# Fetching three sequences' sums and unscaled attention rows one group earlier on SyncE's queue

## The chip, the cores and the metric

The kernel runs on one core of a Trainium2 chip. The metric is the device time of one execution of the whole program in microseconds (us); lower is better. Engines are named as in the profile: PE (TensorE), DVE (VectorE), ACT (ScalarE), POOL (GpSimd) and SP (SyncE). SP does no arithmetic here: it waits on semaphores and issues DMAs, one after the other, in the order of the program.

## What is computed

The reference is a four-layer block on `x` of shape (4, 1024, 128): attention A (with low-rank updates folded into its weights), a mixture of 8 experts with the top 2 of each token, attention B (with a latent key/value projection), and the same experts again. Each layer is added to `x` after a layer norm. Cut to what the change touches:

```python
x = x + _L0_attn_a_ref(_layernorm(x), ...)      # 16 heads of 8, 4 sequences of 1024
x = x + _L0_ffn_ref(_layernorm(x), router, w1, w2)
x = x + _L0_attn_b_ref(_layernorm(x), ...)
x = x + _L0_ffn_ref(_layernorm(x), router, w1, w2)

# in both attentions
attn = softmax(where(causal, q @ k.T / sqrt(8), -inf))
ctx = attn @ v                                   # per head
return ctx.reshape(B, S, 128) @ Wo (+ bias)
```

## The kernel before

The program is a row of stages, each a block that all engines leave together: `project`, `attention`, `close_attention`, `route`, `experts` for layer A, the same for layer B, and `close`. In the trace the tiles of the first attention begin with `aa_` and of the second with `ab_`; those of the stages that close them with `oa_` and `ob_`.

`attention` works through 16 groups of 4 heads (4 groups to a sequence, so 4 sequences). A group runs over 12 units of up to 512 queries by 128 keys: PE makes scores (L858, L862), ACT takes the exponential (L772), POOL zeroes the part above the diagonal of the diagonal tiles (`affine_select`, L736), and PE multiplies by the values (L880). Units 0 to 3 are the lower half of the queries, units 4 to 11 the upper half. The last four units (11 is the last of them) are diagonal tiles. A table of strings (`BODY`) sets what stands in each unit. Each group uses row maxima that were computed one group ahead: PE makes raw scores into a ring, DVE reduces them (L941), POOL splits them into bfloat16 parts, PE turns them (`turn0`, `turn1`, L847), ACT copies them (L756), and SP sends them with two small DMAs of 6 KB into rows of the tile `qS` (`send`, L637). PE waits for the lower half's rows ahead of unit 0 and for the upper half's ahead of unit 4. In the last group DVE has no maxima to reduce.

The values carry a column of ones, so a group's output holds unscaled rows and the sums by which they must be divided. ACT copies the output half by half from PSUM to `oT` (L749) and SP stores it to DRAM as `attention_rows` (`Results.store`, L554). Four more steps of the class `Results` turn this into scaled rows:

- `fetch_sums` (L560) loads the sums of a sequence into `sums`, once its stores have landed.
- `invert` (L564) takes reciprocals on DVE, `put_inverse` (L568) writes them to DRAM as `attention_sums`.
- `fetch_rows` (L573) loads a sequence's unscaled rows into `cT`, which is the tile `xnT`; `fetch_inverse` (L579) loads its reciprocals, spread over the 8 rows of each head, into `spread`, which is the tile `xn`. Each is 512 KB.
- `scale` (L585) multiplies the two. DVE does this for the first three sequences (6 chunks of 512 columns) at the end of its part of `attention`; it waits until all six loads have landed.

All of it for sequences 0 to 2 happens in the last group: the sums are complete after group 11, yet SP reaches `fetch_sums` in the step of group 15. The fourth sequence goes the same way in `close_attention`, where PE multiplies the scaled rows by the output weights (L1002), DVE adds them to `x` (L1058) and starts the next layer norm.

On SP the order of one group is `step`: wait for `turn1`, send the upper half's maxima, store the upper half of the group before, call `half_done`, store the lower half, wait for `turn0`, send the next group's lower half. All these DMAs go through one queue.

Of the kernel before, what the change touches and what calls it, by code (L numbers as in the profile page):

```python
# [15 lines left out]
B = 4  # L16
# [11 lines left out]
GROUPS = B * (H // HG)  # L28
# [138 lines left out]
def use_base(g):  # L167

    return 1 + PER_GROUP * g


def use_at(what, x, last):
    return uses(last).index((what, x))
# [166 lines left out]
def load_group(nc, sp, k, loaded, g, par, half):  # L340

    for large, q, kk, n in ((True, "qL", "kL", LROWS), (False, "qS", "kS", SROWS)):
        for r in range(ROWG):
            rows = slice(64 * r, 64 * r + n)
            cols = slice(half * CH, (half + 1) * CH)
            for dst, dram in ((k[q][par][rows, half, :, :], k[q + "_dram"]), (k[kk][par][rows, :, cols], k[kk + "_dram"])):
                sp.dma_start(dst, bass.AP(dram.tensor, (g * HG + r) * n * S + half * CH,
                                          [[S, n], [ROWG * n * S, SLOTS], [1, CH]])).then_inc(loaded[half][par], 16)
# [239 lines left out]
def attention(nc, tag, v_sb, results, k, loaded, later, later_in, spent):  # L588
# [6 lines left out]
    with ExitStack() as ctx:  # L595
# [34 lines left out]
        @block.sync  # L630
        def _(sp):
            def send(par, half):

                n = PARTS * SLOTS * 4
                for r in range(ROWG):
                    dst = qS[par][64 * r + MROW:64 * r + MROW + PARTS, half, :, :]
                    sp.dma_start(dst.rearrange("a s (i q) -> a (s i) q", q=P),  # L637
                                 mrow[half][n * r:n * (r + 1), :]).then_inc(m_loaded, 16)

            def load(g, par, half):  # L640
                load_group(nc, sp, k, loaded, g, par, half)

            load(1, 1, 0)
            load(1, 1, 1)
            sp.wait_ge(st_free, 1)
            send(0, 0)
            for dst, src in later:
                sp.dma_start(dst, src).then_inc(later_in, 16)

            def step(g, par, first, last, half_done=lambda: None):  # L650
                sp.wait_ge(st_free, use_base(g) + use_at("turn", 1, last) + 1)
                send(par, 1)
                if not first:
                    results.store(sp, oT[1], g - 1, 1)
                half_done()
                results.store(sp, oT[0], g, 0)
                if not last:
                    sp.wait_ge(st_free, use_base(g) + use_at("turn", 0, last) + 1)
                    send(1 - par, 0)

            def step_and_load(g, par, first):
                step(g, par, first, False)
                sp.wait_ge(st_ready, use_base(g) + use_at("scores", (LOW_KEYS_LAST, SLOTS - 1), False) + 1)
                load(g + 2, par, 0)
                sp.wait_ge(st_ready, use_base(g) + use_at("scores", (NU - 1, SLOTS - 1), False) + 1)
                load(g + 2, par, 1)

            def sums():
                for b in range(B - 1):
                    results.fetch_sums(sp, b)  # L670

            step_and_load(0, 0, True)
            with sp.Fori(0, GROUPS // 2 - 2) as i:
                step_and_load(2 * i + 1, 1, False)
                step_and_load(2 * i + 2, 0, False)
            step_and_load(GROUPS - 3, 1, False)
            step(GROUPS - 2, 0, False, False)
            step(GROUPS - 1, 1, False, True, sums)
            for b in range(B - 1):
                results.put_inverse(sp, b)  # L680
            for b in range(B - 1):
                results.fetch_rows(sp, b)
                results.fetch_inverse(sp, b, B - 1)
            results.store(sp, oT[1], GROUPS - 1, 1)
            sp.wait_ge(m_loaded, 2 * GROUPS * NM)
            if later:
                sp.wait_ge(later_in, 16 * len(later))
# [55 lines left out]
        def _(act):  # L743
# [16 lines left out]
            def body(g, nth, par, first, last):  # L760
                base, at, odd = use_base(g), 0, use_base(0) % 2
                for u in range(NU):
                    _, n = unit_cols(u)
                    if not (first and u < PBUF):
                        act.wait_ge(pv_done, NU * g + u - PBUF + 1)
                    for what, x, y in ORDER[u]:
                        if skipped((what, x, y), first, last):
                            continue
                        bank = (odd + at) % 2
                        if what == "scores":  # L770
                            act.wait_ge(st_ready, base + at + 1)
                            nc.scalar.activation(prob[u % PBUF][:, ROWG * x:ROWG * (x + 1), 0:n], st[bank][:, :, 0:n],  # L772
                                                 ACT.Exp, scale=SCALE).then_inc(st_free, 1)
                        elif what == "turn":
                            copy_max(2 * (g + y) + x, x, base + at, bank)
                        elif what == "copy":
                            copy_out(g - y, x, first and x == 0)
                        at += what in USES
                if last:
                    copy_out(g, 1, False)  # L780
# [854 lines left out]
```

## Time and profile before

| | us |
|---|---|
| median of 3 runs | 1672.75 |
| lowest and highest of them | 1670.63, 1677.08 |
| the profiled execution, device time | 1676.15 |
| its span, first to last instruction | 1674.4 |
| mean granted TensorE clock in it, share of 2.4 GHz | 0.882 |

PE is busy for 1368.8 us (82% of the span), DVE for 1092.6, ACT for 866.8 and POOL for 715.7. The busy shares are means over stages with different limits. The two attentions take roughly 400 us each. The stretches that matter here are a few tens of us long: the ends of the two attention stages and the beginning of the stages behind them, around 500 to 550 us and 1317 to 1365 us of the span. The timeline gives for each merged group of instructions its start, its length, its engine and line, and in brackets how long the engine sat idle before it and what ended that.

### The profile page before, as it was taken

Reading aid. Unit: us, or ns where it says so; the run is one execution under the profiler, and the core shown is the slowest. Engines: PE = TensorE matmul, PEld = TensorE weight load, DVE = VectorE, ACT = ScalarE, POOL = GpSimd, SP = SyncE. Lnnn points to the kernel's source line nnn. Section 1 sums busy time; section 2 is a strip of 40 time slices with the busy share of each in tenths; the row PEclk is TensorE's granted clock in tenths of the full one; section 3 lists DMA queues with packets and bytes.
Section 4 is the critical chain, followed back from the end, with each engine's and each line's share of the span. In section 5 each row is a group of like instructions: output and inputs, shape, how many; then the busy total and the mean of one; then the engine's idle time right before and its main releaser. Section 6 shows DMA issues by size and latency. Waiting matters only on the chain. (4 is left out here: it accounts for less than half of the span.)

```text
span 1674.4 us, 40320 instructions
## 1 busy us (share of the span) xinstructions
PE 1368.8 (82%) x12204; PEld 756.4 (45%) x12205; DVE 1092.6 (65%) x2447; ACT 866.8 (52%) x1382; POOL 715.7 (43%) x1372
## 2 busy tenths in 40 slices
PE   4459999999997659988465999999999955689882
PEld 2223433433332638777332343343333335487771
DVE  6468899999993762222373899898998736522223
ACT  2307777777775113333242377777777730233333
POOL 6502322223221627777573132222322346377774
PEclk9759999999998559999776699999999975599996
DMA  4962221222214201111378022222222151011126
GB/s 143 312 204 75 70 69 62 76 62 68 70 54 106 78 7 48 52 51 50 84 255 276 26 75 64 67 73 65 68 70 65 43 134 38 13 51 50 49 51 164
DMA packets 146064, 143.87 MB, mean 86 GB/s; under 512 B 21136, under 2 KB 130896, under 8 KB 145744
## 3 DMA queue, kind: packets, MB, share of 16 engines
q1 hardware_dynamic: 135952, 123.89, 24.6%
q0 software_dynamic: 9216, 18.89, 4.1%
q8 instruction: 29, 0.48, 0.1%
q10 hardware_dynamic: 832, 0.33, 0.1%
q14 instruction: 35, 0.29, 0.1%
HBM read 71.47 MB, written 70.78 MB: 85 GB/s over the span
## 5 line engine op out<-in xcount | busy, mean ns | idle before, releaser
L941 DVE TENSOR_REDUCE ab_ways<-ab_ring 128x1 f32<-128x512 f32 (+2 forms) x576 | 362.8, 684 | 40.6 <-PE ab_ring L803 21.2
L941 DVE TENSOR_REDUCE aa_ways<-aa_ring 128x1 f32<-128x512 f32 (+2 forms) x576 | 362.8, 685 | 40.6 <-PE aa_ring L803 20.8
L772 ACT ACTIVATE ab_prob<-ab_st 128x1024 f32<-128x1024 f32 (+3 forms) x384 | 294.8, 808 | 80.7 <-PE ab_st L862 76.1
L772 ACT ACTIVATE aa_prob<-aa_st 128x1024 f32<-128x1024 f32 (+3 forms) x384 | 294.8, 808 | 80.2 <-PE aa_st L862 75.7
L736 POOL TENSOR_SCALAR_AFFINE_SELECT ab_prob<-ab_prob 128x512 f32<-128x512 f32 x128 | 81.6, 637 | 289.4 <-ACT ab_prob L772 289.4
L736 POOL TENSOR_SCALAR_AFFINE_SELECT aa_prob<-aa_prob 128x512 f32<-128x512 f32 x128 | 81.6, 637 | 287.9 <-ACT aa_prob L772 287.9
L880 PE MATMUL ab_pv<-ab_prob,v 128*32 128x512 f32 (+3 forms) x1536 | 158.5, 501 | 1.4 <-POOL ab_prob L736 0.9
L880 PE MATMUL aa_pv<-aa_prob,v 128*32 128x512 f32 (+3 forms) x1536 | 157.0, 497 | 1.4 <-POOL aa_prob L736 0.9
L858 PE MATMUL ab_st<-qL,kL 48*128 48x512 bf16 (+3 forms) x768 | 133.7, 331 | 6.4 <-ACT ab_mrow L756 4.1
L858 PE MATMUL aa_st<-qL,kL 48*128 48x512 bf16 (+3 forms) x768 | 133.3, 330 | 6.5 <-ACT aa_mrow L756 4.1
L862 PE MATMUL ab_st<-qS,kS 48*128 48x512 bf16 (+3 forms) x768 | 132.0, 327 | 0.0
L862 PE MATMUL aa_st<-qS,kS 48*128 48x512 bf16 (+3 forms) x768 | 131.8, 326 | 0.0
L1354 DVE TENSOR_SCALAR eb_w1e<-w 128x512 f32 x72 | 31.1, 432 | 112.7 <-PE eb_h L1314 107.3
L1354 DVE TENSOR_SCALAR ea_w1e<-w 128x512 f32 x72 | 31.1, 432 | 110.8 <-PE ea_h L1314 109.0
L1369 ACT ACTIVATE eb_hs<-eb_h 128x512 f32<-128x512 f32 x72 | 43.0, 597 | 97.2 <-PE eb_h L1314 97.2
L1369 ACT ACTIVATE ea_hs<-ea_h 128x512 f32<-128x512 f32 x72 | 43.0, 597 | 96.5 <-PE ea_h L1314 96.5
L1283 POOL DMA_INDIRECT eb_xg<-xn_rows,take x72 | 73.3, 1018 | 30.5 <-issue 21.6
L1283 POOL DMA_INDIRECT ea_xg<-xn_rows,take x72 | 72.4, 1005 | 30.5 <-issue 21.6
L1323 PE MATMUL ea_y<-w,ea_hs 128*128 x576 | 82.7, 287 | 0.0
L1314 PE MATMUL eb_h<-eb_xT,eb_w1e 128*128 128x128 f32 x576 | 82.6, 287 | 0.1
L1288 POOL DMA_INDIRECT expert_rows<-ea_yo,give x72 | 71.2, 989 | 26.5 <-issue 19.8
L1314 PE MATMUL ea_h<-ea_xT,ea_w1e 128*128 128x128 f32 x576 | 82.5, 287 | 0.0
(318 smaller groups left out, 2429.2 us busy)
## 6 DMA issues: line engine op xcount, KB each, us to landing
qL<-qL_parts SPq DMA_DIRECT2D x128, 96.0 KB
kL<-kL_parts SPq DMA_DIRECT2D x128, 96.0 KB
attention_rows<-aa_oT SPq DMA_DIRECT2D x32, 256.0 KB, 2.0
attention_rows<-ab_oT SPq DMA_DIRECT2D x32, 256.0 KB, 2.0
qS<-qS_parts SPq DMA_DIRECT2D x128, 48.0 KB
kS<-kS_parts SPq DMA_DIRECT2D x128, 48.0 KB
w<-in_w SPq DMA_DIRECT2D x2, 2048.0 KB, 11.9
xnT<-attention_rows SPq DMA_DIRECT2D x8, 512.0 KB, 6.8
```

Source lines behind the costliest of these rows:

```text
L736: nc.gpsimd.affine_select(out=diag, in_=diag, compare_op=ALU.is_ge, fill=fill, base=0, pattern=[[0, HG], [1, P]], channel_multiplier=-1).t ...
L772: nc.scalar.activation(prob[u % PBUF][:, ROWG * x:ROWG * (x + 1), 0:n], st[bank][:, :, 0:n], ACT.Exp, scale=SCALE).then_inc(st_free, 1)
L858: nc.tensor.matmul(st[bank][:, r, 0:n], kL[par][rows, s, keys], qL[par][rows, c, s, queries], start=True, stop=False, skip_group_check=True)
L862: last = nc.tensor.matmul(st[bank][:, r, 0:n], kS[par][rows, s, keys], qS[par][rows, c, s, queries], start=False, stop=True, skip_group_ch ...
L880: made = nc.tensor.matmul(pv[VW * h:VW * (h + 1), off:off + n], v[par][:, j, h, :], prob[w % PBUF][:, h, 0:n], start=(j == 0), stop=True, ...
L941: nc.vector.tensor_reduce(dst, src, AX.X, ALU.max).then_inc(ring_free, 1)
L1283: pool.indirect_dma_start(xg[t % UNROLL][:], None, xn_dram, bass.IndirectOffsetOnAxis(take[:, t:t + 1], 0)).then_inc(gathered[t % UNROLL], 16)
L1288: pool.indirect_dma_start(y_dram, bass.IndirectOffsetOnAxis(give[:, t:t + 1], 0), yo[t % UNROLL][:], None).then_inc(put[t % UNROLL], 16)
L1314: last = nc.tensor.matmul(h_bank[r % 2][:, f * P:(f + 1) * P], w1e[r % 2][:, f * P:(f + 1) * P], xT[r % 2][:], start=True, stop=True)
L1323: last = nc.tensor.matmul(y_bank[r % 2][:, 0:D], hs[r % 2][:, f, :], w2[:, bass.ds(e, 1), f, :], start=(f == 0), stop=(f == FC - 1))
L1354: nc.vector.tensor_scalar(w1e[r % 2][:], w1[:, bass.ds(e, 1), :].rearrange("p e f -> p (e f)"), 1.0, None, ALU.mult).then_inc(w1_ready, 1)
L1369: nc.scalar.activation(hs[r % 2][:].rearrange("p f s -> p (f s)"), h_bank[r % 2][:], ACT.Gelu).then_inc(h_ready, 1)
```

## The change

Three moves on SP, the same in both attentions. Nothing moves on the other engines, and no DMA is added or removed.

1. `fetch_sums` for sequences 0 to 2 moves from the step of group 15 to behind the step of group 14.
2. `fetch_rows` for sequences 0 to 2 moves with it, from behind the step of group 15.
3. `put_inverse` and `fetch_inverse` for these sequences become the `half_done` of group 15: they stand ahead of the store of its lower half, and no longer behind it.

```diff
-            def sums():
+            def rescale():
                 for b in range(B - 1):
-                    results.fetch_sums(sp, b)
+                    results.put_inverse(sp, b)
+                for b in range(B - 1):
+                    results.fetch_inverse(sp, b, B - 1)
...
             step(GROUPS - 2, 0, False, False)
-            step(GROUPS - 1, 1, False, True, sums)
             for b in range(B - 1):
-                results.put_inverse(sp, b)
+                results.fetch_sums(sp, b)
             for b in range(B - 1):
                 results.fetch_rows(sp, b)
-                results.fetch_inverse(sp, b, B - 1)
+            step(GROUPS - 1, 1, False, True, rescale)
             results.store(sp, oT[1], GROUPS - 1, 1)
```

SP's order before, in the first attention, from the send of group 15's lower half on (L637 are the sends, L554 the stores; in brackets the semaphore that an instruction waits for):

```order
L637 DMA qS<-aa_mrow 3x8x128 [waits aa_st_free]
L637 DMA qS<-aa_mrow 3x8x128
L637 DMA qS<-aa_mrow 3x8x128 [waits aa_st_free]
L637 DMA qS<-aa_mrow 3x8x128
L554 DMA attention_rows<-aa_oT 128x512 [waits a_o_copied]
L560 DMA sums<-attention_rows 128x1x128 [waits a_o_stored] x3
L554 DMA attention_rows<-aa_oT 128x512 [waits a_o_copied]
L568 DMA attention_sums<-inverse 128x128 [waits a_inverted] x3
L573 DMA xnT<-attention_rows 128x1x1024
L579 DMA xn<-attention_sums 128x1x1024 [waits a_inverse_out]
```

Two more pairs of L573 and L579 and the last store follow. SP's order of the change for the same stretch, up to the end of the stage:

```order
L637 DMA qS<-aa_mrow 3x8x128 [waits aa_st_free]
L637 DMA qS<-aa_mrow 3x8x128
L560 DMA sums<-attention_rows 128x1x128 [waits a_o_stored] x3
L573 DMA xnT<-attention_rows 128x1x1024 x3
L637 DMA qS<-aa_mrow 3x8x128 [waits aa_st_free]
L637 DMA qS<-aa_mrow 3x8x128
L554 DMA attention_rows<-aa_oT 128x512 [waits a_o_copied]
L568 DMA attention_sums<-inverse 128x128 [waits a_inverted] x3
L579 DMA xn<-attention_sums 128x1x1024 [waits a_inverse_out] x3
L554 DMA attention_rows<-aa_oT 128x512 [waits a_o_copied] x2
```

Six loads now stand between the two sends of group 15, and the two stores of group 15 stand behind all loads of the stage.

## Rows read from the trace of the kernel before

**Rows 1.** Waits of every engine, 508 to 540 us: who waited for whom, total, times, longest.

```profile
DVE xnT L585 <- DMA xn<-attention_sums: 17.2, 1, 17.2
PEld oa_o L1002 <- DVE xnT L585: 9.4, 1, 9.4
DVE inverse L564 <- DMA sums<-attention_rows: 8.2, 1, 8.2
```

**Rows 2.** Waits of SP alone, 500 to 540 us, same columns (L595 is the stage's end).

```profile
SPq L637 <- ACT aa_prob L772: 13.4, 1, 13.4
SPq L595 <- PEq L595: 7.1, 1, 7.1
```

**Rows 3.** Timeline of DVE, first attention's end: start, length, instruction, idle before.

```profile
506.90 0.25 DVE L948 TENSOR_REDUCE aa_mx<-aa_ways 128x16 f32<-128x96 f32 x1
515.35 2.55 DVE L564 RECIPROCAL inverse<-sums 128x384 f32<-128x384 f32 x1 [8.20 <-DMA sums<-attention_rows]
535.14 3.70 DVE L585 TENSOR_TENSOR xnT<-xnT,xn 128x512 f32<-128x512 f32 x6 [17.24 <-DMA xn<-attention_sums]
...
548.16 0.94 DVE L564 RECIPROCAL inverse<-sums 128x128 f32<-128x128 f32 x1
```

**Rows 4.** Timeline of SP there, DMA issues (the first row holds four, two sends).

```profile
494.95 16.07 SPq L637 DMA_DIRECT2D qS<-aa_mrow  x4
511.06 0.42 SPq L554 DMA_DIRECT2D attention_rows<-aa_oT  x1
511.54 1.95 SPq L560 DMA_DIRECT2D sums<-attention_rows  x3
516.32 0.34 SPq L554 DMA_DIRECT2D attention_rows<-aa_oT  x1
517.93 1.56 SPq L568 DMA_DIRECT2D attention_sums<-inverse  x3
519.53 0.55 SPq L573 DMA_DIRECT2D xnT<-attention_rows  x1
520.74 0.53 SPq L579 DMA_DIRECT2D xn<-attention_sums  x1
...
531.37 0.34 SPq L554 DMA_DIRECT2D attention_rows<-aa_oT  x1
539.12 0.54 SPq L560 DMA_DIRECT2D sums<-attention_rows  x1
```

**Rows 5.** Timelines of SP, ACT and PE there: second send, last copy, PE's unit 4 and restart.

```profile
509.58 1.44 SPq L637 DMA_DIRECT2D qS<-aa_mrow  x2
530.74 0.60 ACT L749 ACTIVATE aa_oT<-aa_pv 128x512 f32<-128x512 f32 x1 [1.97 <-PE aa_pv L880]
513.15 0.39 PE L858 MATMUL aa_st<-qL,kL 48*128 48x512 bf16 x2
539.16 5.46 PE L1002 MATMUL oa_o<-wA_o,xnT 128*128 128x128 f32 x24 [8.48 <-PEq L595]
```

**Rows 6.** The second attention's end: SP's waits, then timelines of SP and DVE.

```profile
SPq L595 <- PEq L595: 6.4, 1, 6.4
1354.63 0.34 SPq L554 DMA_DIRECT2D attention_rows<-ab_oT  x1
1357.66 3.70 DVE L585 TENSOR_TENSOR xnT<-xnT,xn 128x512 f32<-128x512 f32 x6 [18.13 <-DMA xn<-attention_sums]
```

**Rows 7.** DMA queues, 521 to 535 us: the queue's packets, megabytes, share of 16 engines.

```profile
DMA packets 989, 3.36 MB, mean 240 GB/s; under 512 B 107, under 2 KB 107, under 8 KB 989
```

**Rows 8.** Stretches: length, busy of PE, PEld, DVE, ACT, POOL, granted clock, DMA share, GB/s.

```profile
500.00:508.00 8.00, 7.85 (x104) 3.29 (x100) 6.39 (x11) 6.55 (x10) 3.16 (x7) 1.00 0.00 1
532.00:539.00 7.00, 0.00 (x0) 0.00 (x0) 3.70 (x6) 0.00 (x0) 0.00 (x0) 0.50 0.41 106
1354.00:1357.00 3.00, 0.00 (x0) 0.00 (x0) 0.00 (x0) 0.60 (x1) 0.00 (x0) 1.00 0.94 240
1361.00:1364.00 3.00, 2.31 (x11) 2.34 (x12) 0.59 (x2) 0.00 (x0) 2.32 (x6) 0.50 0.08 25
```

**Rows 9.** Timeline of POOL: first and last of the last group's four late selects.

```profile
524.26 0.64 POOL L736 TENSOR_SCALAR_AFFINE_SELECT aa_prob<-aa_prob 128x512 f32<-128x512 f32 x1 [10.35 <-ACT aa_prob L772]
...
528.92 0.64 POOL L736 TENSOR_SCALAR_AFFINE_SELECT aa_prob<-aa_prob 128x512 f32<-128x512 f32 x1 [1.33 <-ACT aa_prob L772]
```

**Rows 10.** Instructions of tile `close_y` (last stage): duration ns min/median/max, first and last start.

```profile
L315 DVE SCALAR_TENSOR_TENSOR x<-close_y,gate,x x32: 335/339/1404, 1655.6 to 1671.3; 128x128 f32<-128x128 f32 x32
L308 POOL TENSOR_TENSOR x<-x,close_y x8: 1257/1264/1398, 1654.4 to 1667.5; 128x512 f32<-128x512 f32 x8
```

**Rows 11.** Instructions of tile `sums`, time from issue to landing of its eight loads.

```profile
DMA to landing us min/median/max: 2.2/2.3/2.7
```

## The prediction

> **What bounds the kernel now.** I read the waits around the end of the first attention first, then the timelines of the engines that they name, and then the same stretch in the second attention.
>
> The longest wait there is DVE's: its scaling instructions sat 17.2 us for the load of the spread reciprocals, and PE's first matmul behind the stage sat 9.4 us for that scaling [rows 1]. The reader should see which instruction ends the stage last. ACT's last copy ends at 530.74 + 0.60 = 531.34, and SP's last store is issued from 531.37 to 531.71 [rows 4, 5]. DVE starts scaling only at 535.14 and ends at 538.84 [rows 3]. The next stage starts on SP at 539.12 and on PE at 539.16, so leaving the stage costs about 0.28 us after DVE's last instruction [rows 4, 5]. SP's own row says it directly: it stood 7.1 us at the stage's end with nothing left to do [rows 2]. In the second attention SP's last store ends at 1354.63 + 0.34 = 1354.97, DVE scales from 1357.66 to 1361.36, and SP stands 6.4 us [rows 6]. These two tails are all the change can reach inside the attentions.
>
> Why is DVE late? Backwards from 535.14: six loads of 512 KB issued from 519.53 on [rows 4], which with one 256 KB store fill the DMA engines at 240 GB/s from 521 to 535 [rows 7]. The reciprocals that they need ran from 515.35 to 517.90, behind the sums, for which DVE had been waiting since 507.15 [rows 3]. Meanwhile SP stood 13.4 us between the two sends of group 15 [rows 2], and the DMA engines moved 1 GB/s between 500 and 508 us [rows 8].
>
> **The change part by part.** All times are on the clock of the profiled execution, first attention.
>
> *Sums and rows behind group 14's send.* The first send is issued from 494.95; two 6 KB DMAs take 1.44 us [rows 4, 5], so SP is free at 496.4. Three sums take 1.95 us of issue and three row loads about 0.55 us each [rows 4]: SP is done at 500.1. It next has something to do at 509.58 [rows 5], so no issue time falls on the path. The sums are in long before DVE ends its maxima at 507.15 [rows 3], and the reciprocals run from 507.2 to 509.7 instead of ending at 517.9. The wait of 8.2 us [rows 1] goes. The three row loads are 1.57 MB, at 240 GB/s [rows 7] 6.6 us. From the issue of the first row load to its first data I allow 1.5 us, an estimate (the load issued at 519.53 had data moving ahead of 521, where the full queue of rows 7 begins). The last row then lands near 500.0 + 6.6 = 506.6.
>
> *The send that they could delay.* Group 15's upper send is issued at 509.58 as before. PE passed its wait for it and began unit 4 at 513.15 without an idle mark [rows 5], so the send had landed by then. It now stands behind loads that have 509.6 − 506.6 = 3 us to spare; cost nothing. If that cover is gone, each us of queue beyond it is a us on PE.
>
> *Reciprocals and their spread rows ahead of group 15's lower store.* After the send SP issues group 14's store at 511.06 and is free at 511.5. DVE's reciprocals ended at 509.7, so three puts follow at once, 1.56 us, to 513.1. Before, the first put started at 517.93 and the first spread load at 520.74, 2.8 us later [rows 4]; so the first spread load goes out near 514.4, and allowing the 256 KB store ahead of the puts (1.1 us at 240 GB/s) no later than 515.5. Three of them carry 1.57 MB: 6.6 us and 1.5 us of start-up, which puts the last landing between 522.5 and 523.6. DVE scales for 3.70 us [rows 3] and ends at 526.2 to 527.3. That is 4 us ahead of ACT's last copy at 531.34. In the second attention the same chain has 1354.97 as its limit and the same distance. The store of the lower half, now behind the loads, was issued at 516.32 [rows 4]; it must have landed when ACT copies the upper half at 530.74 [rows 5]. It goes out near 517 and lands about 525; cost nothing.
>
> *What is late next.* The stage now ends with SP's last store: 531.71 + 0.28 = 531.99 against 539.12 before, a gain of 7.1 us. In the second attention it is the 6.4 us that SP stood [rows 6]. Together **13.5 us**.
>
> *TensorE's clock when the next stage starts.* Before, it was granted half (1.2 GHz) while PE stood from 532 to 539, and in the second attention it was still full (2.4 GHz) from 1354 to 1357 and half when PE restarted [rows 8]. PE now restarts near 532.0 and 1355.3. In the second attention it may restart at full clock. PE's first chunk is 8 of the 24 matmuls that took 5.46 us at half clock [rows 5, 8]: 1.8 us, which would be 0.9. Bounds are 0 and 0.9 us per layer. In the second, POOL's additions of the bias are needed as well and hide about half of it. I take 0.4 in all.
>
> *DVE's scaling beside POOL's selects.* Before, no scaling ran beside them. Now it runs from about 523, and POOL's last four selects start from 524.26 to 528.92 [rows 9]. A row bears on this: DVE's additions with two SBUF inputs take 335 ns at the least and 1404 at the most beside POOL additions of 1264, while POOL's stretch to no more than 1398 [rows 10]. So one engine does stand while the other works. The bounds are 0 and one DVE instruction of 0.62 us (3.70 / 6) for each of four selects, 2.5 us per layer. I take 0.15 per layer, nearer to nothing: POOL's own additions hardly stretched in that row, and the last select, the one the tail hangs on, begins at 528.9, after my end of the scaling even if three selects push it by 3 × 0.64 = 1.9 us (529.2 at the latest). That costs 0.3 in all.
>
> The Trainium skill (SBUF — State Buffer, section "Who interferes with whom") has a rule against this change: a VectorE instruction with two SBUF inputs contends with a GpSimd instruction that reads SBUF, and whichever starts second is fully blocked until the first ends. Rows 10 agree as far as they go: the largest DVE time is its least plus most of a POOL addition. What the rule would give here is the second rival below.
>
> **Sum.** 7.1 + 6.4 + 0.4 − 0.3 = 13.6 us. The profiled execution would take 1676.15 − 13.6 = 1662.55. It lies 3.4 us above the median of the runs, 1672.75; the gain is in two fixed places, so I take it off the median: **1659.1 us**, 0.8% less. About 0.5% (8.4 us) is what a measurement of this kernel can tell from no change.
>
> **The rivals.**
>
> *Slower: the upper send waits behind the row loads.* All DMAs share one queue. If the three row loads drained slowly beside PE's, ACT's and DVE's work, the send would land late, PE would stand at unit 4 and the whole last group move. Break-even is a landing 7.1 us after 513.15, at 520.3: the loads would have to take 20 us from 500, or 79 GB/s. At 60 GB/s they end at 526.2, which is 13.1 us late: 6.0 us lost in the first layer, 6.7 in the second, giving 1685.4. Against it: 240 GB/s was reached while PE, ACT and POOL worked [rows 7], and the queue is otherwise empty at 500 to 508 [rows 8]. For it: only that large loads never stood ahead of a send here. Chance 0.03.
>
> *The selects are blocked for real.* Each of the four late selects waits out a DVE instruction and the chain of ACT, POOL and PE has no slack to take it up: up to 2.5 us per layer, 1659.1 + 5.0 − 0.3 = 1663.8 at the worst, about 1661.3 with half of it. For it: rows 10, and select and scaling now coincide in the first layer. Against: only three selects can meet the scaling, and the last cannot unless the loads are late. Chance 0.14.
>
> *The spread rows are still late.* If the puts or the spread loads took several us longer, say a last landing at 530 rather than 523, DVE would end at 533.7, and the gain shrinks to 5.1 and about 4.4 us: 1663.2. Everything beyond 4 us of delay counts. For it: the store and the puts share the queue. Chance 0.06.
>
> *The next stage gives the gain back.* The fourth sequence's sums, reciprocals and rows could then set its pace. Then 1672.75 stays. Against it: its sums were asked for at 539.12, such a load lands within 2.7 us, and they were used only at 548.16, because DVE had other work first [rows 3, 4, 11]. With a start at 532.0 they are asked for when the last store has landed, near 533.5 to 535.7, and are in by 538.7, and DVE gets to them at 541.0. Chance 0.07, the change not taking effect for any other reason included.
>
> **How the numbers follow.** The forecast has 0.70; its own range is the sum between its bounds and the spread of three runs (6.4 us between the lowest and the highest), 1655.5 to 1662.5. To hold 8 in 10, the range takes in blocked selects and late spread rows: 1655.0 to 1665.0. It leaves out the slower case, the absorbed gain and the far edges. Faster by over 0.5% means under 1664.4: 0.70 of the forecast, nearly all of the blocked selects and two thirds of the late spread rows, 0.87 together. Slower by over 0.5% is the slow send's 0.03. The rest, 0.10, is within 0.5%.
>
> **What would show each step right or wrong.** SP's row loads should stand near 498.5, the reciprocals on DVE near 507.2 with no wait for the sums, the first spread load near 515, the six scalings between 522 and 529 with POOL's selects among them. SP's wait at the stage's end should fall from 7.1 and 6.4 us to a few tenths, and PE's first output matmul should follow ACT's last copy by less than 1 us. PE at unit 4 should have no idle mark. A DVE or POOL instruction there well above 0.64 or 0.69 us speaks for the port, a scaling that ends behind ACT's last copy for the late rows. The prediction fails if the distance from the start of the output matmuls to the end of the program grows by what the attentions lose, or if the last group gets longer than the 21.8 us from its upper send at 509.58 to the end of ACT's last copy at 531.34.

## The result, and the profile after

| | us |
|---|---|
| before, median of 4 runs | 1671.78 (1670.63 to 1677.08) |
| changed kernel, median of 4 runs | 1658.88 (1657.72 to 1662.87) |
| ratio | 0.9921, 95% interval 0.9893 to 0.9948 |
| predicted | 1659.1 (range 1655.0 to 1665.0) |

Two later comparisons on other occasions gave 0.9928 (0.9916 to 0.9941) and 0.9911 (0.9895 to 0.9928). The gain is 11 to 15 us of some 1673. The profiled execution took 1662.87 us with a span of 1661.1.

SP's waits from 508 to 545 us in the changed kernel answer to [rows 2]; the columns are the same.

```profile
SPq L554 <- ACT aa_oT L750: 14.8, 1, 14.8
SPq L637 <- ACT aa_prob L773: 10.0, 1, 10.0
...
SPq L595 <- PEq L595: 0.2, 1, 0.2
```

SP's 7.1 us at the stage's end are 0.2 us now. It waits for ACT's last copy instead, 14.8 us, and its idle time between the two sends shrank from 13.4 to 10.0 us, the loads being issued there. Its timeline, for [rows 4]. In this trace everything from here on lies 1.27 us later than before, since PE turned the last maxima at 509.94 and not at 508.67.

```profile
496.21 1.48 SPq L637 DMA_DIRECT2D qS<-aa_mrow  x2
497.74 1.93 SPq L560 DMA_DIRECT2D sums<-attention_rows  x3
499.71 1.89 SPq L573 DMA_DIRECT2D xnT<-attention_rows  x3
510.85 1.56 SPq L637 DMA_DIRECT2D qS<-aa_mrow  x2
512.46 0.42 SPq L554 DMA_DIRECT2D attention_rows<-aa_oT  x1
512.93 1.41 SPq L568 DMA_DIRECT2D attention_sums<-inverse  x3
515.59 1.87 SPq L579 DMA_DIRECT2D xn<-attention_sums  x3
517.59 15.65 SPq L554 DMA_DIRECT2D attention_rows<-aa_oT  x2
534.94 0.56 SPq L560 DMA_DIRECT2D sums<-attention_rows  x1
```

DVE's timeline, for [rows 3]: the reciprocals follow the maxima without a wait, and the scaling starts at 524.93, or 523.66 on the clock of before, where it was 535.14.

```profile
508.42 2.55 DVE L564 RECIPROCAL inverse<-sums 128x384 f32<-128x384 f32 x1
524.93 5.01 DVE L585 TENSOR_TENSOR xnT<-xnT,xn 128x512 f32<-128x512 f32 x6 [13.95 <-DMA xn<-attention_sums]
535.89 0.69 DVE L1059 TENSOR_TENSOR x<-oa_o,x 128x512 f32<-128x512 f32 x1 [5.96 <-PE oa_o L1003]
```

The same six multiplications take 5.01 us and not 3.70. POOL's timeline shows what they met; the four late selects took 0.64 us each before [rows 9].

```profile
525.54 2.21 POOL L737 TENSOR_SCALAR_AFFINE_SELECT aa_prob<-aa_prob 128x512 f32<-128x512 f32 x2 [10.35 <-ACT aa_prob L773]
528.62 0.77 POOL L737 TENSOR_SCALAR_AFFINE_SELECT aa_prob<-aa_prob 128x512 f32<-128x512 f32 x1 [0.87 <-ACT aa_prob L773]
530.45 0.64 POOL L737 TENSOR_SCALAR_AFFINE_SELECT aa_prob<-aa_prob 128x512 f32<-128x512 f32 x1 [1.06 <-ACT aa_prob L773]
```

The second attention, timelines of DVE, ACT and PE, for [rows 6]:

```profile
1341.27 5.00 DVE L585 TENSOR_TENSOR xnT<-xnT,xn 128x512 f32<-128x512 f32 x6 [13.88 <-DMA xn<-attention_sums]
1348.62 0.60 ACT L750 ACTIVATE ab_oT<-ab_pv 128x512 f32<-128x512 f32 x1 [1.96 <-PE ab_pv L881]
1350.09 2.02 PE L1003 MATMUL ob_o<-b_wo,xnT 128*128 128x128 f32 x16 [1.54 <-PEq L595]
```

**Where the time went.** Four marks cut each layer's stretch into three pieces: PE's turn of the last maxima (the last group's start), the start of ACT's last copy, PE's first output matmul, DVE's first addition of the next stage. The turn of the first attention before and after:

```profile
508.67 0.24 PE L847 MATMUL aa_st<-ident_bf,aa_cut 128*48 128x128 bf16 x1
...
509.94 0.24 PE L848 MATMUL aa_st<-ident_bf,aa_cut 128*48 128x128 bf16 x1
```

The first three marks of the second attention before, and its turn after:

```profile
1330.42 0.24 PE L847 MATMUL ab_st<-ident_bf,ab_cut 128*48 128x128 bf16 x1
1354.00 0.60 ACT L749 ACTIVATE ab_oT<-ab_pv 128x512 f32<-128x512 f32 x1 [1.97 <-PE ab_pv L880]
1361.69 4.25 PE L1002 MATMUL ob_o<-b_wo,xnT 128*128 128x128 f32 x24 [7.75 <-PEq L595]
...
1326.36 0.24 PE L848 MATMUL ab_st<-ident_bf,ab_cut 128*48 128x128 bf16 x1
```

| piece, us | first attention before, after | second attention before, after |
|---|---|---|
| turn to last copy | 22.07, 22.34 | 23.58, 22.26 |
| last copy to PE's restart | 8.42, 1.53 | 7.69, 1.47 |
| restart to DVE's first addition | 2.08, 2.08 | 2.08, 1.79 |
| sum of the differences | −6.62 | −7.83 |

The middle piece is the change's doing: 6.89 + 6.22 = 13.1 us. Of the rest, −0.29 in the second attention is TensorE restarting at its full clock, and the 1.32 us of the second attention's first piece are no gain of the change: before, TensorE's clock fell inside that group. The kernel before, a stretch with the columns of [rows 8] (the granted clock is the third number from the end):

```profile
1333.00:1337.00 4.00, 4.00 (x30) 1.15 (x28) 0.02 (x1) 1.72 (x3) 1.28 (x2) 0.60 0.37 118
```

This fall to half clock in the last group comes and goes from one execution to the next, with and without the change. Where nothing else disturbs the group the last copy comes 22.07 or 22.08 us after the turn at full clock and 23.58 to 23.66 with the fall, so it costs 1.5 to 1.6 us. In a second profile of the changed kernel it fell in the first attention (23.66), in a third in the second (23.59), and in the profiled execution here in neither. The two layers together shortened the span by 14.45 us; the whole span by 13.3, so the rest of the program was 1.15 us longer in this one trace. The stages behind do not give the gain back: from the second restart to the program's end it is 312.7 us before and 311.0 after.

### The profile page after: what moved, and what is told of

The parts are those of the page before. It is cut to its first block and busy times, and to the rows that moved or that the text cites. A ratio compares the mean times of both kernels' runs of the same rounds, so it can differ in the third digit from the quotient of the medians.

```text
span 1661.1 us, 40320 instructions
## 1 busy us (share of the span) xinstructions
PE 1373.1 (83%) x12204; PEld 758.8 (46%) x12205; DVE 1096.5 (66%) x2447; ACT 866.6 (52%) x1382; POOL 712.2 (43%) x1372
```

## The experiments

All times "after the turn" are from PE's turn of the last maxima, as in the table, so that traces can be laid on each other.

**The changed kernel again, and one part undone at a time.**

> The changed kernel once more, beside its variants. Theory (the two tails are gone and nothing else moved): 12 to 14 us below the kernel before, near 1659. Rival (the last groups were luck of the clock in four runs): less than 8 us.

Measured: 1664.30 us, 0.9928 (0.9916 to 0.9941) of a kernel before at 1675.36. The 11 us are a little under the 12 to 14 expected. The rival's less than 8 us lies outside the interval, which begins at 9.9.

Second part undone, that is, the row loads back in the last group:

```diff
                 for b in range(B - 1):
+                    results.fetch_rows(sp, b)
                     results.fetch_inverse(sp, b, B - 1)
...
-            for b in range(B - 1):
-                results.fetch_rows(sp, b)
```

> The change with its second part undone: sums early and puts ahead of the lower store, but the three row loads again in pairs with the spread loads in the last group. Theory A (the stage's end is all that counts, and the DMA engines move 240 GB/s): the puts go out at 512.9 as in the changed kernel, then 3.15 MB and a store of 0.26 MB need 14.2 us from about 516 on, so the last load lands near 529.5 to 530.5, the scaling ends near 534 to 535 and the stage ends 0.5 to 1.5 us later than with the change. Both layers: 1 to 3 us of the 13 given back, 1660 to 1662. Theory B (the early row loads are where the gain comes from): most of the 13 us is given back, above 1668.

Measured: 1663.35 us, 0.9935 (0.9923 to 0.9948). DVE and PE in the second attention, where the turn was at 1327.53 and the clock stayed full:

```profile
1348.04 3.92 DVE L585 TENSOR_TENSOR xnT<-xnT,xn 128x512 f32<-128x512 f32 x6 [19.48 <-DMA xn<-attention_sums]
1352.29 2.02 PE L1002 MATMUL ob_o<-b_wo,xnT 128*128 128x128 f32 x16 [2.76 <-PEq L595]
```

PE restarts 24.76 us after the turn, 1.03 later than with the change (23.73). Theory A holds here: DVE ends the stage again, but by 1 us and not by 7. In the first attention the clock fell, the last copy came at 23.93 and was the last thing again: PE restarts 1.53 us after it, as with the change. Some 0.3 us of that lateness is the scaling's, which ran over the last select: it took 0.90 us and not 0.64.

Third part undone, puts and spread loads behind the lower store:

```diff
-            step(GROUPS - 1, 1, False, True, rescale)
+            step(GROUPS - 1, 1, False, True)
+            rescale()
```

> The change with its third part undone: sums and rows early, but puts and spread loads again behind the lower store of the last group. Theory A: the store waits for ACT's copy that ends at 517.6, so the puts start near 517.9 and not 512.9, the last spread load lands near 529.5, the scaling ends near 533.5 and the stage ends within 0 to 1 us of the changed kernel's: 1659 to 1661. The second attention likewise. Theory B (each part of the change is worth a like share): about 4 us given back, 1663.

Measured: 1663.53 us, 0.9933 (0.9920 to 0.9946). DVE and PE in the first attention, turn at 509.46:

```profile
530.49 3.70 DVE L585 TENSOR_TENSOR xnT<-xnT,xn 128x512 f32<-128x512 f32 x6 [20.00 <-DMA xn<-attention_sums]
534.51 1.83 PE L1004 MATMUL oa_o<-wA_o,xnT 128*128 128x128 f32 x7 [3.05 <-PEq L595]
```

PE restarts 25.05 us after the turn, 1.18 later than with the change (23.87), a little more than the 0 to 1 expected. In the second attention, where the clock fell, PE restarts 2.09 us after the last copy and not 1.47. Each of these two parts can be given up for 0 to 1.2 us per layer, too little to tell by time.

**The first part alone, on the kernel before.**

```diff
+            for b in range(B - 1):
+                results.fetch_sums(sp, b)
-            step(GROUPS - 1, 1, False, True, sums)
+            step(GROUPS - 1, 1, False, True)
```

> The first part of the change alone, on the kernel before: only the three loads of sums go behind group 14's send. Theory (the reciprocals then end by 511, but the puts still stand behind the lower store that waits for ACT's copy, and six loads follow): the puts start 1.2 us earlier, the stage ends about 1.2 us earlier per layer, 2.4 us in all, near 1669.5. Rival (the wait of 8.2 us for the sums was a third or more of the delay): 5 us or more, below 1667.

Measured: 1676.57 us, 1.0002 (0.9992 to 1.0012): no gain that the time shows, and at most 1.3 us by the interval, so less than my 2.4 us and far less than the rival's 5. DVE's wait of 8.2 us is gone, the reciprocals run 1.5 us before the turn and not 6.7 after it. SP's timeline in the first attention (turn at 508.86), then DVE's:

```profile
516.51 0.33 SPq L554 DMA_DIRECT2D attention_rows<-aa_oT  x1
516.88 2.90 SPq L568 DMA_DIRECT2D attention_sums<-inverse  x3
519.82 0.62 SPq L573 DMA_DIRECT2D xnT<-attention_rows  x1
...
534.90 3.70 DVE L585 TENSOR_TENSOR xnT<-xnT,xn 128x512 f32<-128x512 f32 x6 [25.01 <-DMA xn<-attention_sums]
```

The puts did start 1.24 us earlier (8.02 us after the turn, before 9.26), but the three took 2.90 us to issue and not 1.56, and the row loads began where they had begun (10.96 after the turn, before 10.86). The scaling starts 26.04 us after the turn, before 26.47, and PE restarts at 30.06, before 30.49: 0.43 us gained. What held the long issue up was not tested. With the third part undone, where the puts follow that store as well, they took 2.65 us in the first attention; in the second attention of the same two traces they took 1.41 and 1.44.

The second attention does not compare with that of the kernel before, where the clock had fallen: its lower store was late by that, so SP came to the puts only at 9.52, and the reciprocals, done at 9.11, were not late at all. With the sums early and the clock full the puts start at 8.03 and PE restarts 29.16 us after the turn (at 1331.64):

```profile
1360.80 4.74 PE L1000 MATMUL ob_o<-b_wo,xnT 128*128 128x128 f32 x24 [7.15 <-PEq L595]
```

That is 1.3 us less than the 30.49 of the first attention before, near the 1.2 expected. So this part alone is worth 0.4 to 1.3 us per layer at full clock in these two traces, not nothing, but the time does not show it.

**The send behind the loads.** The changed kernel with more row loads of 512 KB, into unused places, between the two sends. Their data is not used.

```diff
+            for i, dst in enumerate((extra[:, 0, :], extra[:, 1, :], results.cT[:, 3 * S:4 * S])):
+                src = bass.AP(results.o_dram.tensor, (i % 3) * H * VW * S, [[VW * S, H], [S, HD], [1, S]])
+                sp.dma_start(dst, src).then_inc(results.extra_in, 16)
             step(GROUPS - 1, 1, False, True, rescale)
+            sp.wait_ge(results.extra_in, 48)
```

> The changed kernel with three more row loads of 512 KB into unused places between the two sends of the last group; their data is not used. Theory A (one queue in order at 240 GB/s): six loads end 13.1 us after 501.2, at 514.3, the send lands near 515 where PE wants it at 514.4, so PE stands about 0.5 us per layer and the time grows by 1 us. Theory B (a small DMA passes large ones): no change.

Measured: 1661.52 us, 0.9912 (0.9889 to 0.9935). By time nothing; in the trace theory A. PE at unit 4 of the first attention:

```profile
514.41 0.39 PE L865 MATMUL aa_st<-qL,kL 48*128 48x512 bf16 x2 [1.07 <-DMA qS<-aa_mrow]
```

PE stood 1.07 us for the send; in the changed kernel there is no such mark. (The last copy came at 23.90, but the clock also fell late in this group, so not all of that is the send's.) In the second attention there is no mark either: the clock had fallen ahead of unit 4, and PE came to it 5.88 us after the turn, with the change 4.49. In the second version the spread tile's places take three more loads, and the spread loads wait for all of them.

> The changed kernel with six more row loads there, unused as well, and the spread loads held until they have landed. Theory A (one queue in order at 240 GB/s, the slower rival of the prediction made real): nine loads end 19.7 us after 501.2, at 520.9; the send lands near 521.3, PE stands 6.5 to 7 us ahead of unit 4 in each layer, TensorE's clock may fall and add 1 to 2 us, and the time is 13 to 17 us above the change: 1672 to 1676, no faster than the kernel before. Theory B (the send passes the loads): PE does not stand; only the held spread loads cost, 5 to 6 us per layer, visible as DVE's wait and not as a wait at unit 4.

Measured: 1681.76 us, 1.0032 (1.0019 to 1.0044) of the kernel before, so slower than it. PE at unit 4 of the first attention:

```profile
523.51 0.61 PE L866 MATMUL aa_st<-qL,kL 48*128 48x512 bf16 x2 [7.11 <-DMA qS<-aa_mrow]
```

The stretches around it, columns as in [rows 8]:

```profile
512.00:514.00 2.00, 1.64 (x16) 0.34 (x12) 0.00 (x0) 1.78 (x4) 1.08 (x2) 0.92 1.05 244
...
518.00:520.00 2.00, 0.00 (x0) 0.00 (x0) 0.00 (x0) 0.00 (x0) 0.00 (x0) 0.50 1.02 236
...
524.00:526.00 2.00, 2.00 (x16) 0.62 (x16) 0.00 (x0) 1.35 (x2) 0.00 (x0) 0.50 0.00 1
```

Two sends of 6 KB waited behind loads that moved 236 to 244 GB/s, and PE stood 7.11 us. In these runs the sends landed behind the loads that were issued before them, and the second attention shows the same 7.11 us. The last copy came 32.16 us after the turn in both attentions, 9.8 to 9.9 us later than with the change: 7.1 of standing and the rest mostly work at half clock before and after it (PE's products of unit 3 took 2.36 us and not 1.28). My estimate for the whole was 13 to 17 us above the change; it is 5.5 us above the kernel before of that comparison (1676.22), and so 17 to 21 us above the change, which gained 11 to 15. The traces agree: the two restarts come 10.2 and 10.0 us later than with the change. Six more loads are 13.1 us of queue for a stall of 7.1, three more are 6.6 us for 1.07: the changed kernel's loads have 5.5 to 6 us to spare.

**DVE's scaling and POOL's selects.** Two more DVE instructions behind the scaling, results unused, placed to run over the last select:

```diff
+                    for i in range(2):
+                        cols = slice((6 + i) * CH, (7 + i) * CH)
+                        nc.vector.tensor_tensor(results.cT[:, cols], results.spread[:, cols], results.spread[:, cols], ALU.add)
```

> The changed kernel with two more DVE additions of 128x512 behind the scaling, both inputs in SBUF, result unused. They run near 529.9 to 531.2, over POOL's last select. Theory (a select waits while a two-input DVE instruction runs): the last select takes 0.9 to 1.3 us and not 0.64, and ACT's last copy comes 0.2 to 0.6 us later per layer. Rival (POOL is not held up by DVE): 0.64 us and no delay.

The control replaces each by `nc.vector.tensor_reduce(..., results.spread[:, cols], AX.X, ALU.max)`.

> The control for the two-input additions: the changed kernel with two more DVE maximum reductions of 128x512 behind the scaling, a single input in SBUF, result unused. They also run near 529.9 to 531.2. Theory (only instructions with two SBUF inputs hold up a select): POOL's last select takes 0.64 us as in the changed kernel and ACT's last copy is not later. Rival (any DVE work on SBUF holds it up): 0.9 to 1.3 us, as with two inputs.

One execution each (1661.79 and 1662.52 us); the trace is the measurement. Two inputs, DVE, POOL and ACT in the first attention (turn at 509.16):

```profile
529.19 1.72 DVE L976 TENSOR_TENSOR xnT<-xn 128x512 f32<-128x512 f32 x2
529.42 0.94 POOL L737 TENSOR_SCALAR_AFFINE_SELECT aa_prob<-aa_prob 128x512 f32<-128x512 f32 x1 [1.30 <-ACT aa_prob L773]
531.55 0.60 ACT L750 ACTIVATE aa_oT<-aa_pv 128x512 f32<-128x512 f32 x1 [2.27 <-PE aa_pv L881]
```

One input (turn at 509.31):

```profile
529.33 1.27 DVE L976 TENSOR_REDUCE xnT<-xn 128x1 f32<-128x512 f32 x2
529.57 0.63 POOL L737 TENSOR_SCALAR_AFFINE_SELECT aa_prob<-aa_prob 128x512 f32<-128x512 f32 x1 [1.30 <-ACT aa_prob L773]
531.39 0.60 ACT L750 ACTIVATE aa_oT<-aa_pv 128x512 f32<-128x512 f32 x1 [1.96 <-PE aa_pv L881]
```

In both a DVE instruction began 0.23 to 0.24 us ahead of the select. With two inputs the select took 0.94 us and the last copy came 22.39 us after the turn; with one, 0.63 and 22.08. The 0.31 us go straight through to the end of the group. The second attentions of the same two traces repeat it on the third select, again with the added instructions 0.40 and 0.41 us ahead of it and the clock fallen in both; two inputs first, then one:

```profile
1344.13 0.77 POOL L737 TENSOR_SCALAR_AFFINE_SELECT ab_prob<-ab_prob 128x512 f32<-128x512 f32 x1 [0.87 <-ACT ab_prob L773]
1344.25 0.64 POOL L737 TENSOR_SCALAR_AFFINE_SELECT ab_prob<-ab_prob 128x512 f32<-128x512 f32 x1 [0.87 <-ACT ab_prob L773]
```

The last copy came at 23.76 and 23.61, but the first two selects differed there as well (2.14 and 1.99 us together), so the 0.15 us are not the third's alone. The control also shows how much is chance: in the control's first attention the first three selects met the scaling and took 0.69, 0.64 and 0.68 us, where the changed kernel's first two took 2.21 together and its third 0.77.

The Trainium skill (SBUF — State Buffer, section "Who interferes with whom") says that a VectorE instruction with two SBUF inputs contends with a GpSimd instruction that reads SBUF, the later one standing until the first is through, and that one with a single SBUF input outside the two-port modes does not. These two runs agree: 0.94 against 0.63 us for the same select. Of the addition ahead of it, 0.62 us long and begun 0.23 us earlier, some 0.39 us were left, an estimate from these rows, and the select was 0.31 longer. The scaling's 5.01 us against 3.70 is the other side of it.

**Versions meant to beat the change.** First, the scaling of two sequences waits for their four loads alone, which count on a semaphore of their own, `early_in`:

```diff
-        eng.wait_ge(self.rows_in, 32 * (B - 1 if n < 2 * (B - 1) else B))
+        eng.wait_ge(*((self.early_in, 64) if n < 4 else (self.rows_in, 32 if n < 2 * (B - 1) else 64)))
```

> A version meant to beat the change: the scaling of the first two sequences waits for their own four loads only, so four of the six chunks run in the gap in which POOL has no select. Theory (the last group grew by 0.27 us because POOL's selects stood behind DVE's two-input scaling): the four chunks run near 521.5 to 524.5, at most the first select is stretched, and the time from PE's turn of the last maxima to ACT's last copy falls from 22.34 back to 22.1 us; 0.3 to 0.5 us in all, so 1658.5, not to be told from the change by time. Rival (the selects were late for another reason, say the DMA traffic): 22.3 us stays and DVE's chunks make no difference to POOL.

Measured: 1663.90 us, 0.9926 (0.9913 to 0.9938). In the second attention the last two chunks ran into the first selects, which took 2.13 us together, and the last copy came at 22.25 as with the change. The expectation of 22.1 missed; the trace does not speak for the rival either, since chunks did meet selects. Next, on top of this, the last two chunks held behind the last select:

```diff
                     for n in range(2 * (B - 1)):
+                        if n == 4:
+                            dve.wait_ge(sel_done, NDIAG * GROUPS)
                         results.scale(dve, nc.vector, n)
```

> The two-step version with its last two chunks held until POOL's last select is done, so that no scaling instruction meets a select but by chance. Theory (selects and scaling exclude each other): the two chunks run from about 20.9 to 22.2 us after PE's turn of the last maxima, all four selects take 0.64 us, the scaling sums to 3.7 us and ACT's last copy comes at 22.07 and not 22.3 (23.6 where the clock falls inside the group); 0.2 us per layer, not to be told by time from the change. Rival (the selects are late for another reason): 22.3 stays.

Measured: 1658.49 us, 0.9917 (0.9903 to 0.9930). DVE's timeline in the first attention, turn at 508.82:

```profile
521.50 2.50 DVE L585 TENSOR_TENSOR xnT<-xnT,xn 128x512 f32<-128x512 f32 x4 [11.65 <-DMA xn<-attention_sums]
529.75 1.29 DVE L585 TENSOR_TENSOR xnT<-xnT,xn 128x512 f32<-128x512 f32 x2 [5.75 <-POOL aa_prob L737]
```

All eight late selects of both attentions took 0.63 or 0.64 us, the scaling 3.79, and the last copy came at 22.08 in the first attention and, with the clock fallen, at 23.58 in the second: the times of undisturbed groups. The theory holds. What it saves is the 0 to 0.27 us that the changed kernel's traces lose here. Last, on top of v3, ACT issues the stage's last store itself:

```diff
-            results.store(sp, oT[1], GROUPS - 1, 1)
...
                 if last:
                     copy_out(g, 1, False)
+                    results.store(act, oT[1], g, 1)
```

> The same with the stage's last store issued by ACT itself behind its last copy, so SP arrives at the stage's end early. In the changed kernel PE restarts 0.57 us after SP's last issue ends, where it restarted 0.32 us after DVE's last instruction before. Theory (the longer way out belongs to SP as the last to arrive): the restart comes 0.2 to 0.4 us sooner after ACT's last copy than the 1.53 us of the changed kernel. Rival (ACT's issue costs as much as SP's hop): no difference or up to 0.3 us later.

> The changed kernel beside its two successors, for the time on the same chip: 11 to 14 us below the kernel before. In the group before the end, ACT's last copy at 22.1 to 22.4 us after PE's turn of the last maxima where TensorE's clock stays full, 23.6 where it falls there.

Measured: 1655.95 us, 0.9903 (0.9889 to 0.9917), beside 1658.24, 0.9911 (0.9895 to 0.9928), of the changed kernel. It is the lowest median, but the intervals overlap. ACT and PE in the first attention:

```profile
533.61 0.60 ACT L749 ACTIVATE aa_oT<-aa_pv 128x512 f32<-128x512 f32 x1 [1.96 <-PE aa_pv L881]
534.24 0.38 ACTq L554 DMA_DIRECT2D attention_rows<-aa_oT  x1
535.09 2.02 PE L1005 MATMUL oa_o<-wA_o,xnT 128*128 128x128 f32 x16 [1.54 <-PEq L595]
```

PE restarts 1.48 us after the last copy's start, with the change 1.53, and 1.47 in the second attention, as with the change. The rival holds: who issues the store does not matter here. The waits behind the selects it has in common with v3.

## Why the prediction was right, and where its steps missed

**What bounds the stage.** Right: the last of the load chain, then DVE's scaling, with SP standing 7.1 and 6.4 us at the exit. Those waits are 0.2 us now in both attentions.

**The path of the loads.** On the clock of before, row loads went out at 498.44 (predicted from 498.5), the reciprocals ran from 507.15 (507.2), the first spread load at 514.32 (514.4) and the scaling began at 523.66 (522.5 to 523.6). Its end, 528.7 (524.93 + 5.01 − 1.27), missed the 526.2 to 527.3: the working left out of the sum that DVE would itself stand behind selects, 1.3 us. It cost nothing as an end, because 3 us still lay between it and SP's last store. With one part undone that margin is what is spent first.

**The sum's main term.** 13.5 us predicted, 13.1 measured between last copy and restart. The term that was mis-sized is the cost of leaving the stage: 0.28 us, read to SP's next instruction where DVE was last, was used for a stage in which SP is last. Measured alike, to PE's first matmul, it was 0.32 and 0.33 us after DVE's last instruction in the two attentions before. After SP's last issue it is 0.57 in the first attention (533.24 to 533.81) and 0.51 in the second. That is 0.25 and 0.18 us too little, together the 0.4 between 13.5 and 13.1. The ACT-issued store shows that it is not saved by letting SP come early.

**The clock term.** 0.4 us taken. In this trace it is 0.29 in the second attention and nothing in the first. In the second, DVE's addition waits for POOL's additions of the bias too, as the prediction said. Stretches of the first attention show why it gained nothing, with the granted clock as the third number from the end:

```profile
530.00:533.00 3.00, 1.42 (x16) 0.16 (x8) 0.00 (x0) 0.91 (x2) 0.64 (x1) 1.00 0.00 0
533.00:534.00 1.00, 0.19 (x1) 0.22 (x2) 0.00 (x0) 0.00 (x0) 0.00 (x0) 0.63 0.25 94
534.00:536.00 2.00, 2.00 (x10) 2.00 (x11) 0.11 (x1) 0.00 (x0) 0.00 (x0) 0.50 0.22 84
```

The clock was full until 533 and fell to half (1.2 GHz) just ahead of PE's restart at 533.81. In two other profiles of the same kernel PE restarts at full clock behind the first attention too, and DVE's addition comes 1.17 us after it and not 2.08, the 0.9 of the upper bound.

**The port term.** 0.15 us per layer taken, 0.27 and 0.18 measured (22.34 and 22.26 against the 22.07 and 22.08 of undisturbed last groups), and in the other full-clock groups of this kernel nothing (22.08, second profile) and 0.07 (22.15, third). The delay follows how long the first two late selects took from the start of the first to the end of the second: 1.73 us undisturbed, 1.86 for 22.08, 2.03 for 22.15, 2.14 for 22.26, 2.21 for 22.34. So the chain took up the first 0.2 us or so, and what lay beyond went through to the last copy. The second rival's mechanism is real and shown by the pair of runs; its price of up to 2.5 us per layer did not occur, since a select waits out only what is left of one DVE instruction (0.31 us where it was measured), and part of that is taken up. The last select did not meet the scaling with the change, and was late because those ahead of it were. But the working did not carry that: it had the scaling end at 529.2 at the latest and the select begin at 528.9, which is before. Where the loads were late, with the second or third part undone, it did meet the scaling and took 0.90 and 0.82 us.

By one of its own signs the prediction missed here: the last group should take no longer than 21.8 us from its upper send to the end of ACT's last copy, and it took 22.03 (510.85 to 532.88), the 0.27 us of this term.

**The slower rival** did not happen, as its 240 GB/s said, but the runs with more loads show the mechanism: the sends land behind the loads, and nine loads in place of three make the kernel slower than before. The prediction gave 3 us to spare and the runs show 5.5 to 6: it counted up to the send's issue at 509.58, and PE reaches unit 4 only 3.6 us later [rows 5]. Its 79 GB/s as break-even also left out that a standing PE comes back at half clock (0.50 from 524 to 526 in the run with nine).

**The two remaining rivals** (late spread rows, gain given back) fell with the trace: the fourth sequence's sums were asked for at 534.94, as soon as SP saw the last store landed, and DVE took the reciprocals at 542.81, 9.00 us after PE's restart as before.

**The number.** The sum was 13.6 us; the medians give 12.9, with 8.7 to 17.9 in the interval. That 1659.1 lies 0.2 us from the measured median is in part luck: the kernel before had a median 1 us lower than the one the sum was taken from, which more than made up for the 0.7 us by which the gain fell short.

## What to carry to other kernels

Find the chain that ends last, and ask of each part of a change what it does to that chain's end, not to its own wait: the wait of 8.2 us for the sums was the most visible after DVE's, and taking it away alone gained at most 1.3 us by time, while either of the other two moves, together with it, gained nearly everything. Once the next thing in line ends the stage (here ACT's last copy), further slack is worth nothing in time, but it is what keeps small disturbances off the path. Ahead of a small urgent transfer on the same queue, count the bytes that stand before it.

## What was not expected of the hardware

- Leaving a stage took PE 0.32 us when DVE's instruction was the last, 0.51 to 0.57 us after SP's last DMA issue, and 0.47 us after ACT's (534.62 to 535.09).
- Three DMA issues that take 1.41 to 1.56 us elsewhere took 2.90 and 2.65 us in two first attentions behind the lower store, and 1.94 and 2.53 us in the second attentions with three and six more loads. They follow a store at once in the changed kernel too (1.41), so that alone is not it. Why was not tested.
- TensorE's granted clock fell to half for a while in 13 of the 28 last groups of the fourteen traces, 2 to 4 us after the turn, with PE at work; the kernel before has it too. It adds 1.5 to 1.6 us where nothing else disturbs the group. That is more than the parts of the change and the versions meant to beat it differ by, so they are compared by marks in the traces.
